# A recommendation tower on one core: layers of the third tile and the dense transposes moved in TensorE's order, layer 3 turned to one result per partition, four stores instead of one

### What is the reference?

```python
e = stack([tbl_f[ids[:, f]] for f in range(26)], axis=1)         # 512 x 26 x 128
combined = concatenate([dense[:, None, :], e], axis=1)           # 512 x 27 x 128
inter = einsum('bnd,bmd->bnm', combined, combined)               # Gram matrix per sample
z = concatenate([dense, inter[:, TRIU_I, TRIU_J]], axis=1)       # 128 + 351
h = concatenate([z, dense], axis=1)                              # 607
h = maximum(h @ W_top1 + b_top1, 0)                              # 512
h = maximum(h @ W_top2 + b_top2, 0)                              # 256
y = h @ W_top3                                                   # 512 x 1
```

### What does the change do?

The dense inputs' transposes (`inputs`) and the last groups of tile 0 move earlier among the lookups. One group of tile 1 more stands ahead of the Gram stage of tile 0, and so the rest of that tile's groups shift by one; VectorE and ScalarE exchange some copies of groups. The second half of layer 1 and layer 2 of tile 2 move from between and behind the quarters of tile 3's Gram stage to ahead of its groups 4 and 5. Behind that stage now stand the dense part of layer 1, layer 3 of tile 2 and four matmuls whose result nobody reads. Layer 3 has h2 as the stationary operand and streams w3's column: one result per partition. Each tile's results are stored by a transfer of their own, 128 partitions of 4 bytes.

```diff
--- before.py
+++ after.py
@@ -28,6 +28,7 @@
 PACK = P // QUAD
 NCH = 3
 WARM = 5
+KEEP = 4
 
 
 def chunk_blocks(n_features):
@@ -58,9 +59,9 @@
         2: [("group", 0, 0)],
         3: [("group", 0, 1)],
         4: [("group", 0, 2)],
-        5: [("group", 0, 3)],
-        7: [("group", 0, 4), ("group", 0, 5)],
-        8: [("inputs", 0, 0), ("inputs", 0, 1)],
+        5: [("group", 0, 3), ("inputs", 0, 1)],
+        6: [("group", 0, 4), ("group", 0, 5)],
+        7: [("inputs", 0, 0)],
     }
     order = []
     for o in range(lookups):
@@ -79,11 +80,12 @@
     def behind(t):
         return [("layer2", t - 1, 0), ("layer2", t - 1, 1), ("dense", t, 0), ("layer3", t - 1, 0)]
 
-    order += groups(1, 0) + gram(0, groups(1, 1), groups(1, 2), groups(1, 3), [("dense", 0, 0)])
-    order += groups(1, 4, 5) + groups(2, 0) + [("zt", 0, 0)] + groups(2, 1)
+    order += groups(1, 0, 1) + gram(0, groups(1, 2), groups(1, 3), groups(1, 4), [("dense", 0, 0)])
+    order += groups(1, 5) + groups(2, 0) + [("zt", 0, 0)] + groups(2, 1)
     order += gram(1, half(0, 0), half(0, 1), groups(2, 2), behind(1)) + [("zt", 1, 0)] + groups(2, 3, 4, 5)
     order += gram(2, half(1, 0), half(1, 1), groups(3, 0), behind(2)) + [("zt", 2, 0)] + groups(3, 1, 2)
-    order += half(2, 0) + groups(3, 3, 4, 5) + gram(3, half(2, 1), [], [], behind(3)) + [("zt", 3, 0)]
+    order += half(2, 0) + half(2, 1) + groups(3, 3) + [("layer2", 2, 0), ("layer2", 2, 1)] + groups(3, 4, 5)
+    order += gram(3, [], [], [], [("dense", 3, 0), ("layer3", 2, 0), ("warm", 3, 0), ("zt", 3, 0)])
     return order + half(3, 0) + half(3, 1) + [("layer2", 3, 0), ("layer2", 3, 1), ("layer3", 3, 0)]
 
 
@@ -116,7 +118,7 @@
     STEPS = steps(NL)
 
     uses = [step for step in STEPS if step[0] in ("inputs", "group", "zt")]
-    BY_V = [("inputs", 0, 0)] + [("group", t, g) for t, g in ((0, 0), (0, 2), (1, 1), (1, 3), (2, 1), (2, 3), (3, 1), (3, 3))]
+    BY_V = [("inputs", 0, 0)] + [("group", t, g) for t, g in ((0, 0), (0, 2), (1, 0), (1, 2), (1, 4), (2, 1), (2, 3), (3, 1), (3, 3))]
     COPIED_BY = ["V" if use in BY_V else "A" for use in uses]
     NC = K1 + K2 + K2
     assert N % NCH == 0 and N <= QUAD and TABLES <= NL and RCH[:-1] == [RMIN] * (NL - 1) and CH <= P and K1 == 4 and PACKS == QUAD and K2 == 2 and TILES == 4 and NG == 6
@@ -158,7 +160,7 @@
         cols = sb("cols", [P, NC], F32)
         h1 = sb("h1", [P, K1, P], F32)
         h2 = sb("h2", [P, K2, P], F32)
-        y = ids_i[0:1, :].bitcast(F32)
+        y = sb("y", [P, TILES], F32)
 
         xt = x_all[:, PAD:].rearrange("p (s f) -> p s f", f=N)
         tr_ps = banks("tr_ps", 2)
@@ -253,7 +255,7 @@
             return l2_ps[m][:, 0:P]
 
         def layer3_ps():
-            return l2_ps[0][0:1, P:2 * P]
+            return l2_ps[0][:, P:P + 1]
 
         def group_to_xt(copy, t, g):
             n, f = len(GROUPS[g]), GROUPS[g][0] + 1
@@ -289,9 +291,10 @@
             sp.dma_start(w1d[:], W1[D + PAIRS:2 * D + PAIRS, :]).then_inc(s_w1, 16)
             sp.dma_start(w1z[:], W1_pairs.rearrange("k p n -> p k n")).then_inc(s_w1z, 16)
             sp.dma_start(w2[:], W2.rearrange("(k p) n -> p k n", p=P)).then_inc(s_w2, 16)
-            sp.wait_ge(s_y, TILES)
-            sp.dma_start(out.rearrange("b o -> o b"), y).then_inc(s_out, 16)
-            sp.wait_ge(s_out, 16)
+            for t in range(TILES):
+                sp.wait_ge(s_y, t + 1)
+                sp.dma_start(out[t * P:(t + 1) * P, :], y[:, t:t + 1]).then_inc(s_out, 16)
+            sp.wait_ge(s_out, 16 * TILES)
 
         @block.gpsimd
         def _(pool):
@@ -449,9 +452,15 @@
                 pe.wait_ge(s_h2v, t + 1)
                 pe.wait_ge(s_h2a, t + 1)
                 for k in range(K2):
-                    last = nc.tensor.matmul(layer3_ps(), w3_col[:, k:k + 1], h2[:, k, :],
+                    last = nc.tensor.matmul(layer3_ps(), h2[:, k, :], w3_col[:, k:k + 1],
                                             start=(k == 0), stop=(k == K2 - 1))
                 last.then_inc(s_l3, 1)
+
+            def keep_warm():
+
+                pe.wait_ge(s_h2a, TILES - 1)
+                for _ in range(KEEP):
+                    nc.tensor.matmul(l2_ps[1][:, P:2 * P], ident[:], ident[:], start=True, stop=True)
 
             warm()
             spread_ids(0, want(0))
@@ -477,6 +486,8 @@
                     layer2(t)
                 elif what == "layer3":
                     layer3(t)
+                elif what == "warm":
+                    keep_warm()
 
         @block.vector
         def _(dve):
@@ -618,7 +629,7 @@
 
             def result(t):
                 act.wait_ge(s_l3, t + 1)
-                nc.scalar.copy(y[0:1, t * P:(t + 1) * P], layer3_ps()).then_inc(s_y, 1)
+                nc.scalar.copy(y[:, t:t + 1], layer3_ps()).then_inc(s_y, 1)
 
             for o in range(RING):
                 build(o)
```

### Where does the old version spend its time?

How to read it: one execution, slowest core, us unless ns; L and a number is a source line. 1 busy time by engine, 2 the same in 40 slices (tenths; PEclk the granted TensorE clock), 3 DMA queues, 4 the chain that set the end, 5 groups by cost and what they waited for, 6 DMA issues and landing times.

```text
span 114.5 us, 3368 instructions
## 1 busy us (share of the span) xinstructions
PE 99.3 (87%) x1481; PEld 79.7 (70%) x1481; DVE 63.3 (55%) x91; ACT 53.6 (47%) x83; POOL 70.6 (62%) x75
## 2 busy tenths in 40 slices
PE   4949999999999999967995988869999837999892
PEld 4626676686776888856783877748897715997780
DVE  5399999999999999532246210920135330036120
ACT  4199979999899794642114103150222311101221
POOL 2777777778686777777777767767777740000000
PEclk9999999999999999997699999999999995589999
DMA  2999999969992111122122212211211220000000
GB/s 42 248 280 275 253 265 239 235 190 288 259 253 69 49 49 46 46 53 66 47 52 66 54 53 56 66 46 52 73 47 46 60 60 0 6 6 0 0 6 1
DMA packets 5878, 11.45 MB, mean 100 GB/s; under 512 B 1974, under 2 KB 3006, under 8 KB 5863
## 3 DMA queue, kind: packets, MB, share of 16 engines
q1 hardware_dynamic: 3686, 6.77, 23.0%
q0 software_dynamic: 2176, 4.46, 15.3%
HBM read 11.23 MB, written 0.00 MB: 98 GB/s over the span
## 4 chain that ended last, share of the span: by engine, by line
PE 65%; POOL 15%; DVE 6%; issue 6%; ACT 3%; DMA 2%; POOLq 1%
PE mm_ps L358 33%; POOL emb L311 14%; PE gram_ps L395 8%; PE mm_ps L427 8%; PE tr_ps L379 6%; DVE zf L529 5%; PE mm_ps L321 2%; DMA emb<-in_tbl,idx 2%; PE gram_ps L348 2%; PE l_ps L348 2%; PE l_ps L443 2%; ACT apart L579 1%; POOLq L125 1%; PE l_ps L452 1%; DVE x_all L511 1%
## 5 line engine op out<-in xcount | busy, mean ns | idle before, releaser
L311 POOL DMA_INDIRECT emb<-in_tbl,idx x68 | 69.8, 1026 | 22.1 <-issue 20.1
L358 PE MATMUL mm_ps<-hot_ring,part_ring 125*128 125x512 f32 x144 | 39.5, 427 | 1.4 <-ACT part_ring L584 1.4
L358 PEld LDWEIGHTS mm_ps<-hot_ring,part_ring 125*128 125x128 f32 x144 | 28.3, 204 | 9.7 <-ACT part_ring L584 2.2
L529 DVE STREAM_TRANSPOSE zf<-gram_ps 128x96 f32<-128x96 f32 x36 | 10.2, 283 | 18.6 <-PE gram_ps L395 17.5
L502 DVE TENSOR_TENSOR hot_ring<-gram_ps,row 125x1536 fp32r<-125x1536 f32 x10 | 17.1, 1749 | 1.4 <-PE l_ps L348 1.3
L379 PE MATMUL tr_ps<-ident,emb 128*128 128x128 f32 x68 | 12.5, 299 | 5.4 <-DMA emb<-in_tbl,idx 2.6
L395 PE MATMUL gram_ps<-x_all 128*32 128x27 f32 x1024 | 14.5, 205 | 1.9 <-ACT x_all L260 1.0
L395 PEld LDWEIGHTS gram_ps<-x_all 128*32 128x32 f32 x1024 | 12.3, 121 | 5.0 <-issue 2.7
L260 ACT COPY x_all<-tr_ps 128x128 f32<-128x128 f32 (+2 forms) x16 | 8.3, 546 | 15.2 <-PE tr_ps L379 15.1
L427 PE MATMUL mm_ps<-zt,w1z 126*128 126x128 f32 x96 | 13.8, 300 | 0.6 <-ACT zt L264 0.6
L591 ACT COPY x_all<-mm_ps 128x512 f32<-128x512 f32 x9 | 10.8, 1203 | 6.8 <-PE mm_ps L358 6.7
(11 more groups left out here) (39 smaller groups left out, 53.9 us busy)
## 6 DMA issues: line engine op xcount, KB each, us to landing
table_ring<-in_tbl SPq DMA_DIRECT2D x9, 448.0 KB
emb<-in_tbl,idx POOLq DMA_INDIRECT x68, 2.9
w1z<-in_W_pairs SPq DMA_DIRECT2D x1, 756.0 KB
w<-in_W_top SPq DMA_DIRECT2D x1, 512.0 KB
table_ring<-in_tbl SPq DMA_DIRECT2D x9, 52.0 KB
dense_sb<-in_r_dense_features SPq DMA_DIRECT2D x1, 256.0 KB, 4.2
w1a<-in_W_top SPq DMA_DIRECT2D x1, 256.0 KB, 3.7
w1d<-in_W_top SPq DMA_DIRECT2D x1, 256.0 KB, 5.9
```

The costliest lines, as they stand in the source:

```text
L311: nc.gpsimd.indirect_dma_start(out=emb[:, t % 2, COL[f], :], out_offset=None, in_=tables[f], in_offset=bass.IndirectOffsetOnAxis(ap=idx[:, ...
L358: last = nc.tensor.matmul(mm_ps[o % 2][:, 0:B], part(o, k)[:, c * D:(c + 1) * D], hot(o, c, c + 1), start=(c == 0 and k == 0), stop=(c == ...
L529: nc.vector.transpose(zf[:, :, end - QUAD:end], gram[:, c:c + NCH, :]).then_inc(s_zf, 1)
```

### How long did it take before?

| | |
|---|---|
| median of 3 runs | 116.23 us (116.1 to 116.31) |
| the profiled execution | 116.31 us, span 114.5 us |
| TensorE busy | 99.3 us (87%) |
| GpSimd busy (gather issues) | 70.6 us (62%) |
| VectorE, ScalarE busy | 63.3 us (55%), 53.6 us (47%) |
| mean granted TensorE clock | 0.955 |

### Did it help?

Run time went up by 14.9%.

The kernel became slower: 135.66 us median against 116.27 us, ratio 1.1489 with a 95% interval of 1.1424 to 1.1553. The ratio is taken over undisturbed executions alone (5 of the 12 after the change) and is therefore lower than that of the medians. The profiled execution after took 132.67 us, with a span of 130.9 us against 114.5 us, 16.4 us more.

What follows compares the result with a forecast made beforehand. Where the change acts, the kernel was taken to wait for the gathers, which GpSimd issues without a gap. The terms 2.8 - 0.8 - 0.5 = 1.5 us gained gave 114.7 us, 8 times in 10 between 113.4 and 116.3 us.

Steps and rivals of the forecast that it cites:

- the last store: At the span's end: 128 pieces of 4 bytes instead of one row, 0.5 us allowed on top of 1.5 us.
- The early moves: In the lookups: dense transposes remove TensorE's 1.72 us stall at 52.37 us; it reaches the 89.4 us group about 2 us early.
- a half clock behind an idle: Layer 1 of tile 2, after idling at the 89.4 us group: about 1.6 us given back, weighed at a half, 0.8 us.
- The late moves: Last tile: Gram stage ends about 1.9 us earlier, layer 3 of tile 2 saves 0.85 us; 2.8 us at full clock.
- Layer 3 itself stays equal: Layer 3, turned to one result per partition: its own time stays about equal.
- The rival that the prediction named as the strongest: Clock falls at 90 us, low through tile 2's layers 1, 2 into the Gram stage: about 117.5 us; slower overall 0.13.

### Why was the prediction wrong?

The prediction was 114.7 us, within 113.4 to 116.3 us, faster than before. The kernel took 135.66 us. The main cause is the new form of the stores: each writes 128 pieces of 4 bytes that lie side by side, 512 bytes in all, in HBM. With layer 3 turned and these stores put into the kernel before, and no step moved, the kernel took 131.68 us against 115.77 us. The prediction failed in three terms: the last store, the first three stores, and the moves into the lookups.

**The last store: allowed 0.5 us, cost 6.3 us.** The step said that 128 pieces instead of one row would add half a microsecond to the 1.5 us from the store's issue to the end of the span. It took 7.9 us. The number of pieces isn't what costs: with the same 128 pieces of 4 bytes written 512 bytes apart, the last store ended 1.7 us after its issue. The Trainium skill says in "DMA: Bandwidth & Descriptors", section Specifications, that below 512 bytes the DMA engine does a read-modify-write. No run shows a read-modify-write singly. Both forms have pieces of 4 bytes, and 8.7 us against 1.7 us shows that here the size of a piece alone doesn't make the cost; that the pieces lie side by side does. That several read-modify-writes of one place follow one another would explain it; this is not shown, nor is the spacing between 4 and 512 bytes from which a store is quick.

**The first three stores: priced at nothing, cost about 7 to 8 us.** The prediction has no term for them and gives no reason; nothing waits for their results before the end. That is the second missed term and the larger one. While such a store's writes are under way, the DMA engines are 0.83 and 0.91 busy where they were 0.18, at about the same GB/s. It is the packets of the gathers that take longer. From 78 to 79 us in the kernel after the change, and then from 81 to 82 us in the one with the first three stores spaced (packets, MB, share of 16 engines' time):

```profile
q0 software_dynamic: 24, 0.07, 153.3%
```

```profile
q0 software_dynamic: 32, 0.07, 25.7%
```

That is 1.0 us a packet against 0.13 us. The instruction queue's packets are slowed too. One block of instructions (16 KB, shown as 0.02 MB) that began between 80 and 81 us after the change took 29.6% of 16 engine microseconds, that is 4.7 us:

```profile
q8 instruction: 1, 0.02, 29.6%
```

With the moves but with the row store and layer 3 of before, such a block that began between 101 and 102 us took 6.1%, about 1.0 us:

```profile
q8 instruction: 1, 0.02, 6.1%
```

TensorE stood from 81.65 us on, at first for 2.47 us, with no semaphore to wait for, and 64 Gram matmuls took until 89.1 us; the clock then fell to half. With the pieces of the first three stores spaced by 512 bytes, and all else alike, TensorE had no such stop in tile 2, and the last result came at 114.87 us instead of 122.84 us. With the three stores side by side in a scratch tensor the stop came back, and the last result at 120.88 us. So that the stores make the stop in tile 2 is shown; that TensorE waits for its instructions is read from the traces, and no run isolates it. What speaks for it most is the last tile's Gram stage. In the seven traces in which TensorE stops there, a block of instructions takes 0.9 to 3.2 us, and TensorE goes on 1.2 to 1.5 us after that block is done: after the change the block ran from 106.90 to 108.80 us and TensorE stood until 110.21 us. In tile 2 the fit is looser: the block was done at 84.77 us, two matmuls ran before that, at 84.12 us, and the rest came singly or in small groups until 89.1 us. The Trainium skill says in "Runtime: NRT & Kernel Launch", section Instruction fetch mechanics, that each engine's instruction memory is refilled in blocks of 16 KiB by a DMA queue of the sequencer's own, "mostly hidden". The size agrees with the packets here. By the reading above the refill is not hidden in this kernel, where the stops without a releaser reach 2.47 and 3.20 us.

**The early moves: counted as the end of a 1.72 us stall, they made one of 3.32 us.** The prediction said that moving the dense transposes into the lookups brings TensorE to the last gathers about 2 us early. With all the moves, but the row store and layer 3 of before, it came 4.1 us late (93.55 against 89.42 us). The step looked at TensorE's order only. The transpose of the small weights moved to a place where its PSUM bank holds a group that VectorE copies last in a queue of 4.6 us of one-hot work, so TensorE stood in the middle of the lookups. Half clock followed that stall: the granted clock was 0.50 from 44 to 46 us, and sixteen lookup matmuls took 5.53 us, 1.6 us more than the 3.92 us at full clock after the change, where the stall was 3.02 us. So the prediction's fear of a half clock behind an idle came true in the lookups and not at the gathers, for which it had set 0.8 us aside: there the clock was 1.00 from 84 to 104 us with the moves alone. These early moves were never run by themselves; their cost is the difference between the kernel with all moves and the one with the late moves alone.

**The late moves: the mechanism held, the size was cut.** The step said that it is worth 2.8 us to run the second half of layer 1 and layer 2 of tile 2 ahead of the last gathered groups, at full clock, and layer 3 of tile 2 behind the dense part. With these moves alone the kernel took 115.39 us against 116.96 us, 1.6 us less. The clock was full as forecast, 1.00 from 84 to 104 us. The missing 1.2 us are less than one new stop in the Gram stage: its 256 short matmuls now run in one piece, and TensorE stops after the 177th for 2.04 us with no semaphore to wait for. The reading, argued and not isolated, is that it uses up its instructions faster than the next block comes, and that layer 1's matmuls inside that stage had given the fetch time: in the kernel before, a block came from 97.7 to 98.8 us, within the 2.93 us of layer 1's twelve matmuls that began at 96.80 us. The early and late moves together are slower than before by 2.4% (118.8 us against 115.77 us), so the early ones outweigh this gain.

**Layer 3 itself stays equal: right.** The last tile's layer 3 took 0.60 us before the change and 0.58 us after it. One reading of a row was off, though the sum doesn't use it: the group of the last tile that TensorE meets at 93.15 us is the fourth, not the third, which it meets at 89.42 us.

The sum, by the profiled spans: 16.4 us = 6.3 us of tail + 3.1 us by which the moves alone make the last result later + 7.0 us that are left for the first three stores. The parts don't simply add: put into the kernel before without any move, layer 3 and the stores brought 15.0 us of span, so the moves added only 1.4 us on top. The rival that the prediction named as the strongest, a clock that falls at 90 us, for 117.5 us, was not what happened; the half clock from 86 to 88 us followed TensorE's stop.

### What carries over to other kernels?

Don't store a result of one number per partition as adjacent pieces of 4 bytes: here one such store took 7.9 us against 1.5 us for a row of 2 KB from one partition, and three in mid-kernel made the last result some 7 us later, though nobody waited for it. Ask of any transfer that is "off the path" what else shares the DMA engines, instructions included. Before a step is moved in one engine's static order, look up where every other engine's counterpart then stands, above all who frees the bank it writes.

### What did the runs show of the hardware that was not expected?

- A store of 128 pieces of 4 bytes side by side took 7.9 and 8.7 us, and four such stores overlapping 10.2 us, from issue to the end of the span. With the pieces 512 bytes apart it took 1.7 us.
- During such a store with gathers in flight the DMA engines show 0.83 to 0.91 busy at 41 to 55 GB/s, most of it in the gathers' packets. During the last one, with no other traffic, they show 0.04 and less, and its own 144 packets take 1.0% of 16 engines' time from 123 to 131 us, 1.3 us in all; yet the span ends 7.9 us after the issue. So the time passes behind the packets that the profile shows, by elimination in the completion of the writes; no run shows that by itself.
- A long run of short matmuls can end in a stop of TensorE, by the reading above because it outpaces its instructions: 177 Gram matmuls in 1.69 us, then 2.04 to 2.15 us without a releaser where no adjacent stores are in mid-kernel, and 2.82 and 3.20 us where they are. It comes at the same matmul in every kernel with the late moves.
- TensorE's stall of 3.32 us in the lookups was followed by a granted clock of 0.50; in the profiled execution after the change the same stall lasted 3.02 us, and the clock stayed at 1.00.
